# Two transformer layers on eight cores: the order in which each engine walks the programs' steps, laid anew

## The edit

The five lists are replaced by five others. The set of steps is the same, each program still takes its own steps in its own order, and no instruction, buffer, semaphore or wait differs; what differs is how the programs' steps are interleaved in each engine's queue. The diff, cut to the whole list of scalar and the starts, ends or transitions of the others (about 40 lines of each list):

```diff
--- before.py
+++ after.py
@@ -1770,215 +1770,184 @@
 ORDERS = {
+    "sync": one_by_one(
+        "score1 12, attention0 3, weigh1 1, project0 1, score1 4, prep1 1, loads 1, project0 2, turns0 1, project0 1, "
+        "attention1 1, prep1 3, prep0 4, tail 4, prep0 5, weigh0 37, network 37, project0 1, network 48, attention1 "
+        "3, prep1 1, project0 1, prep1 1, turns1 2, project0 1, turns1 10, weigh1 26, turns0 13, attention0 2, "
+        "project0 1, attention0 1, score0 6, turns0 3, network 4, project0 3, weigh1 16, project1 2, project0 1, "
+        "prep1 2, project1 1, score0 4, project0 3, weigh1 1, turns1 4, project0 2, tail 2, score1 1, score0 1, "
+        "weigh0 1, score0 2, weigh0 2, attention0 2, project0 2, attention0 1, prep1 1, attention1 1, attention0 1, "
...
+        "project1 2, attention0 1, project1 1, network 1, project1 2, weigh0 1, project1 4, attention1 1, attention0 "
+        "2, attention1 1, project1 4, attention1 4, project1 1, attention1 1, loads 1, attention0 1, project1 2, "
+        "attention0 1, project1 1, attention1 1, project1 4, attention1 1, attention0 2, project1 4, gated4 1, "
+        "attention1 4, weigh1 1, project1 1, attention1 3, project1 1, attention1 6, attention0 1, attention1 19, "
+        "prep0 1, loads 1, prep0 9, gated0 1, prep0 1, gated0 5, prep0 8, gated0 2, prep0 2, gated1 1, gated0 1, "
+        "prep0 2, gated1 1, prep0 2, gated1 1, gated0 1, gated1 1, prep0 1, gated1 1, prep0 2, gated1 1, gated0 1, "
...
     "tensor": one_by_one(
-        "project0 1, network 3, project0 1, network 1, project0 8, network 3, project0 3, network 1, project0 4, "
-        "attention0 2, network 1, attention0 2, loads 1, attention0 3, prep1 1, attention0 1, project0 1, weigh1 1, "
-        "loads 1, attention0 1, project0 1, attention0 1, project0 2, attention0 2, project0 2, attention0 1, "
...
-        "gated6 2, gated7 1, gated0 1, gated6 1, gated7 1, gated6 2, gated7 1, gated6 3, gated7 3, prep1 1, gated7 3, "
-        "gated6 1, gated7 5, gated5 2"),
+        "loads 1, project0 1, network 1, weigh1 1, network 1, loads 2, prep0 1, network 1, project0 1, network 1, "
+        "project0 1, network 1, project0 2, gated0 1, project0 1, prep0 1, project0 3, network 1, project0 1, "
...
+        "score1 1, gated5 2, weigh1 2, gated6 2, gated5 1, score1 1, weigh1 1, gated5 1, weigh1 1, gated5 3, weigh1 "
+        "1, gated6 1, weigh1 1, gated6 1, prep1 1, weigh1 3, gated6 1, weigh1 1, gated6 3, gated7 3, gated6 1, gated7 "
+        "1, gated6 1, gated7 1, gated6 2, gated7 1, gated6 1, gated7 2, gated6 1, gated7 6"),
     "vector": one_by_one(
-        "project0 6, network 2, turns1 2, network 1, project0 1, network 1, turns1 1, network 1, turns1 2, turns0 5, "
-        "turns1 1, attention0 1, turns0 5, turns1 2, project0 1, loads 1, network 1, weigh1 1, turns1 1, score0 1, "
-        "network 1, project0 3, network 1, turns1 1, turns0 1, network 2, project0 2, weigh0 1, project0 2, loads 1, "
...
-        "gated5 1, gated6 1, weigh1 1, gated6 3, gated7 1, gated6 1, gated7 1, gated6 2, gated7 2, gated6 1, gated7 2, "
-        "gated6 1, gated7 8"),
+        "turns0 1, loads 2, weigh0 1, attention0 1, weigh1 1, attention1 1, loads 1, project0 1, network 1, project0 "
+        "2, network 3, project0 3, turns0 1, project0 2, turns0 1, project0 1, network 3, turns0 2, score0 1, network "
+        "2, project0 1, weigh0 1, turns0 3, project0 1, turns0 1, project0 1, network 1, project0 4, attention0 5, "
...
+        "2, gated6 1, weigh1 1, gated6 5, gated7 1, gated6 1, gated7 3, gated6 2, gated7 2, gated6 1, gated7 4, "
+        "gated6 1, gated7 4"),
     "scalar": one_by_one(
-        "project0 2, gated6 2, project0 5, tail 1, gated1 1, gated5 1, tail 2, network 1, tail 1, project0 1, "
-        "network 1, project0 1, network 1, attention1 1, project0 1, network 2, attention1 1, attention0 1, network 2, "
-        "project0 3, attention0 2, project0 1, attention0 2, gated3 1, attention0 1, network 1, project0 1, network 1, "
-        "project0 1, network 1, project0 2, attention1 1, project0 1, tail 1, gated3 1, attention0 1, loads 1, "
-        "gated5 1, attention0 3, project0 1, attention0 1, attention1 1, attention0 1, project0 1, attention0 1, "
-        "project0 3, attention0 1, project0 4, attention0 5, project0 1, attention0 1, attention1 1, project0 1, "
-        "attention0 1, project0 1, attention1 1, project0 1, attention0 6, loads 1, attention0 3, project0 1, "
-        "attention0 1, gated2 1, attention0 2, network 3, attention0 1, network 1, gated7 2, network 1, attention0 1, "
-        "network 2, attention0 1, network 1, turns1 1, attention0 1, network 1, score0 1, attention0 1, network 4, "
-        "attention0 2, network 5, attention0 2, loads 1, network 9, attention0 1, network 3, attention0 1, network 6, "
-        "attention0 1, network 4, attention0 1, network 1, gated1 1, network 1, attention0 3, project1 1, network 11, "
-        "tail 1, project1 1, network 2, project1 2, network 1, tail 2, project1 1, network 1, tail 1, network 3, "
-        "project1 6, network 8, tail 1, weigh0 1, project1 1, network 2, project1 1, tail 1, project1 1, network 1, "
-        "project1 1, network 2, project1 1, network 8, attention1 3, network 3, project1 1, attention1 2, tail 1, "
-        "project1 1, attention1 1, project1 3, attention1 1, weigh1 1, project1 2, attention1 1, project1 2, "
-        "attention1 1, turns0 1, attention1 1, project1 1, prep0 1, project1 1, attention1 1, project1 3, "
-        "attention1 4, project1 2, attention1 5, prep0 1, attention1 3, prep0 2, score1 1, attention1 2, prep0 2, "
-        "attention1 4, prep0 1, attention1 2, prep0 4, attention1 1, turns0 1, attention1 1, prep0 1, attention1 1, "
-        "prep0 1, attention1 3, turns0 1, prep0 1, score0 1, attention1 3, gated2 1, turns0 1, prep0 2, score0 1, "
-        "attention1 1, project1 1, turns0 1, attention1 1, prep0 1, attention1 1, weigh0 1, prep0 1, score0 1, "
-        "weigh0 1, prep0 2, weigh0 1, turns0 1, weigh0 2, prep0 1, weigh0 1, prep0 1, score0 1, turns0 1, gated0 1, "
-        "prep0 1, turns0 1, score0 1, weigh0 1, turns0 1, weigh0 1, prep0 1, score0 1, weigh0 3, gated0 1, prep0 1, "
-        "gated4 1, score0 1, prep0 1, gated0 1, prep0 3, weigh0 2, turns0 1, prep0 1, weigh0 1, turns0 1, score0 1, "
-        "prep0 1, turns0 1, weigh0 1, score0 1, prep0 1, weigh0 1, gated0 1, weigh0 1, score0 1, weigh0 1, prep0 1, "
-        "turns0 1, weigh0 1, gated0 2, weigh0 1, prep0 1, weigh0 1, gated0 1, weigh0 1, gated0 1, weigh0 1, gated0 2, "
-        "prep0 1, prep1 1, score0 1, turns0 1, weigh0 1, prep1 1, gated0 2, score0 1, weigh0 1, turns0 1, weigh0 1, "
-        "prep1 1, score0 1, weigh0 1, prep1 1, weigh0 2, gated1 1, turns0 1, weigh0 1, prep1 1, weigh0 1, prep1 1, "
-        "weigh0 2, score0 1, gated1 1, weigh0 1, gated1 1, prep1 1, gated1 1, turns0 1, gated1 2, prep1 1, gated1 2, "
-        "prep1 1, gated1 1, score0 1, prep1 2, turns1 1, weigh0 1, gated2 1, turns1 1, prep1 1, score0 1, weigh0 1, "
-        "gated2 1, turns1 1, weigh0 2, prep1 1, weigh0 2, prep1 1, weigh0 1, prep0 1, score1 1, prep1 1, turns1 1, "
-        "weigh0 1, gated2 1, weigh1 1, gated2 1, weigh0 2, gated2 2, prep0 1, gated2 1, score1 1, prep1 5, gated2 1, "
-        "score1 1, turns1 1, weigh1 1, prep1 1, score1 1, prep1 1, turns1 1, gated3 1, weigh1 1, prep1 1, gated4 1, "
-        "weigh1 3, gated3 1, gated4 1, prep1 1, weigh1 1, score1 1, turns1 1, gated3 1, weigh1 2, prep1 1, gated2 1, "
-        "turns1 1, gated3 5, weigh1 3, score1 1, prep1 4, weigh1 1, score1 1, turns1 1, prep1 1, weigh1 1, turns1 1, "
-        "score1 1, weigh1 1, gated4 1, turns1 1, gated4 1, prep1 1, score1 1, gated4 1, prep1 1, weigh1 1, gated4 1, "
-        "weigh1 2, gated4 1, prep1 1, weigh1 1, turns1 1, score1 1, turns1 1, weigh1 2, gated4 1, weigh1 2, prep1 2, "
-        "gated4 2, prep1 1, score1 1, turns1 1, weigh1 1, score1 1, weigh1 1, turns1 1, gated3 1, weigh1 1, prep1 1, "
-        "weigh1 2, score1 1, weigh1 1, gated5 2, turns1 1, gated5 1, weigh1 5, gated5 2, score1 1, gated5 1, score1 1, "
-        "weigh1 1, gated5 1, weigh1 3, score1 1, weigh1 2, gated5 1, gated6 1, weigh1 1, gated5 1, weigh1 1, gated4 1, "
-        "gated6 1, gated4 1, weigh1 1, gated6 1, weigh1 1, gated6 3, gated5 3, gated6 1, gated7 1, gated6 2, gated7 2, "
-        "gated6 1, gated7 1, gated6 2, gated4 2, gated7 8"),
+        "loads 1, gated2 1, score1 1, loads 1, weigh0 1, project0 3, gated3 1, gated6 1, project0 1, gated7 1, "
+        "attention1 3, attention0 5, gated3 1, project0 1, attention1 1, project0 1, attention1 1, network 1, "
+        "project0 1, gated5 1, network 1, project0 1, tail 1, attention1 1, project0 1, gated2 1, project0 1, gated6 "
+        "1, network 4, gated1 1, network 2, project0 1, network 2, attention0 1, project0 2, turns0 1, project0 3, "
```

(73 more changed lines are left out.)

## What the kernel has to compute

```
x = layernorm(x + attention0(x))         # 16 heads of 8, rotary, softmax over 256 keys
x = layernorm(x + ffn0(x))               # silu(x W1 s1) * (x W2 s2); gelu(. H1 s); gelu(. H2 s); . W3 s3 (hidden 512)
x = layernorm(x + attention1(x))         # 16 heads of 8, head mask, biases
x = layernorm(x + local(x))
# local(x): two layers of
#   h = shift_token(x); q, k, v = h @ wqkv (8 heads of 64); q, k l2-normalised, scaled, rotary
#   x = x + (attention in windows of 64 over this and the window before) @ wo
#   h = layernorm(shift_token(x)) * g + b; a, g = h @ w1 + b1; x = x + (a * gelu(g)) @ w2 + b2
```

## Baseline

| | before |
|---|---|
| time, median of 3 (range) | 459.85 us (459.3 to 459.95) |
| span of the profiled execution, slowest core (others) | 459.0 us (454.8 to 458.0) |
| TensorE matmul busy | 380.6 us, 83% |
| VectorE busy | 334.3 us, 73% |
| ScalarE busy | 295.7 us, 64% |
| GpSimd busy | 194.3 us, 42% |
| mean granted TensorE clock | 0.964 |
| ScalarE table loads from 225 us on | 7 at L1640 (gelu) and 6 at L1398 (exp), 1283 ns each |

### One profiled run, no edit

The page is one execution under the profiler, slowest core; times in us unless marked ns, Lnnn a source line. Parts: engine busy times, 40 slices in busy tenths (PEclk is TensorE's granted clock), DMA queues, the critical chain, the costliest instruction groups (busy, mean ns, idle before and its releaser), DMA issues. The chain is left out here.

```text
span 459.0 us, 10216 instructions; the slowest of 8 cores (454.8 to 459.0 us)
## 1 busy us (share of the span) xinstructions
PE 380.6 (83%) x3624; PEld 259.8 (57%) x3624; DVE 334.3 (73%) x750; ACT 295.7 (64%) x601; POOL 194.3 (42%) x291
## 2 busy tenths in 40 slices
PE   3579677799988897848789988998989999998863
PEld 2324343357865675424345665777877777776752
DVE  6397988674146444676997979999989899865653
ACT  1425576685336422655767778898998898978621
POOL 1997431110012201221176668691859393820220
PEclk9999999899999999788999999999999999999975
DMA  7930220000001201452001033100020101010000
GB/s 202 235 90 21 65 74 3 3 3 1 1 1 38 72 1 36 133 115 59 20 1 27 2 99 100 36 2 14 5 56 4 36 2 38 1 37 25 1 23 24
DMA packets 26708, 19.62 MB, mean 43 GB/s; under 512 B 4225, under 2 KB 23298, under 8 KB 26658
## 3 DMA queue, kind: packets, MB, share of 16 engines
q1 hardware_dynamic: 26658, 18.97, 16.4%
HBM read 8.54 MB, written 0.52 MB: 20 GB/s over the span
## 5 line engine op out<-in xcount | busy, mean ns | idle before, releaser
L588 DVE TENSOR_REDUCE attention_row_max<-psum 128x2 f32<-128x512 f32 x128 | 81.3, 683 | 28.2 <-PE psum L490 27.3
L619 ACT ACTIVATE attention_prob<-psum 128x512 f32<-128x512 f32 x128 | 70.0, 596 | 29.3 <-PE psum L495 28.7
L490 PE MATMUL psum<-attention_k_stack,attention_q_stack 64*128 64x256 bf16 x256 | 47.8, 301 | 26.5 <-DVE attention_row_max L588 14.3
L1447 POOL TENSOR_TENSOR local_qk<-local_terms 128x256 f32<-128x256 f32 x64 | 47.3, 760 | 21.3 <-DVE local_terms L1266 21.1
L1459 POOL TENSOR_TENSOR local_rlength<-local_length_held,base_minus_half 128x8 f32<-128x8 f32 x32 | 54.5, 1702 | 2.7
L1398 ACT ACTIVATE local_prob_q<-psum,local_bias,local_rlength 128x128 f32<-128x128 f32 x128 | 48.3, 463 | 5.3 <-DVE local_bias L1303 4.9
L490 PEld LDWEIGHTS psum<-attention_k_stack,attention_q_stack 64*128 64x128 bf16 x256 | 15.9, 98 | 60.3 <-DVE attention_row_max L588 37.5
L85 PE MATMUL psum<-local_w_qkv_parts,local_shifted_parts 128*128 128x512 f32 x144 | 45.6, 426 | 1.6 <-DVE local_terms L1266 0.9
L85 PE MATMUL psum<-network_hid,network_h_parts 128*128 128x512 f32 x192 | 46.6, 396 | 0.0
L495 PE MATMUL psum<-attention_q_stack,attention_k_stack 64*128 64x256 bf16 x256 | 43.8, 288 | 0.8 <-ACT attention_prob L619 0.7
L1266 DVE TENSOR_TENSOR local_terms<-psum,local_rotary 128x512 f32<-128x512 f32 x64 | 40.9, 680 | 0.2 <-ACT local_squares L1353 0.2
(11 more groups left out here) (189 smaller groups left out, 939.6 us busy)
## 6 DMA issues: line engine op xcount, KB each, us to landing
attention_q_stack<-attention_qk_part SPq DMA_DIRECT2D x48, 64.0 KB, 2.0
attention_k_stack<-attention_qk_part SPq DMA_DIRECT2D x48, 64.0 KB, 2.0
local_v_middle<-local_v SPq DMA_DIRECT2D x12, 132.0 KB, 2.4
local_w_qkv<-in_local_w_qkv SPq DMA_DIRECT2D x2, 768.0 KB, 9.3
network_whole<-in_ffn_h SPq DMA_DIRECT2D x1, 1024.0 KB, 8.3
network_hid<-in_ffn_h SPq DMA_DIRECT2D x1, 1024.0 KB, 12.0
gated_w<-in_gated_w SPq DMA_DIRECT2D x2, 384.0 KB, 3.4
local_v_middle<-local_late_v SPq DMA_DIRECT2D x4, 132.0 KB, 2.5
```

The source lines that it names most:

```text
L490: return nc.tensor.matmul(self.scores_q[e][:, qt, :], q[first:first + GROUP_ROWS, u, P * qt:P * qt + P], k[first:first + GROUP_ROWS, u, :] ...
L588: nc.vector.tensor_reduce(self.row_max[(n + 1) % 2][:, :, 2 * u + e], self.scores_q[e], AX.X, ALU.max).then_inc(self.max_found, 1)
L619: nc.scalar.activation(self.prob[u % 4][:, e, :, :], self.scores_k[e], ACT.Exp, scale=float(HD) ** -0.5).then_inc(self.exp_done, 1)
L1447: nc.gpsimd.tensor_tensor(to[:, :, e, :], own[:, :, e, :], other[:, :, 1 - e, :], ALU.add).then_inc(self.added, 1)
```

## Measured

The edit cost 1.5% of the run time.

The new interleave is slower: 467.48 us, the median of four runs (465.69 to 469.46), beside 459.9 us for the kernel before, run again beside it (four runs, 459.3 to 462.83). The ratio is 1.0154, with a 95% interval of 1.012 to 1.0188. The profiled execution took 469.46 us; its slowest core spans 467.5 us and the others 460.9 to 463.3 us, where the cores of before spanned 454.8 to 459.0 us. So a typical core lost about 5 us, and the slowest one lost more. The work is unchanged: the head of the page after differs from before by 2.4 us of TensorE, 5.3 us of VectorE and 1.3 us of each of the other two, and ScalarE still loads its tables seven and six times.

What follows compares the result with a forecast made beforehand. The prediction took the work as the same, so that only waits between engines could change. From 459.85 us, minus 3 us for the passage behind the feed-forward, plus 0.5 us at the start, gave 457.4 us, range 451.5 to 462.5 us.

Steps and rivals of the forecast that it cites:

- The step on the start: At the start, GpSimd splits the first batch's maxima about 3.5 us later; 0.5 us let through: plus 0.5 us.
- The step on the passage behind the feed-forward: First feed-forward to second attention's last batch: 1.5 us from ScalarE's shared wait, 1.5 us from earlier stacks: minus 3 us.
- The rest is noise of a microsecond or two: Everywhere else in the kernel: the remaining reordering was taken as noise of a microsecond or two either way.
- The strongest way to the other side: Start: late maxima hold TensorE, all 3.5 us reach the attention, later passage gains nothing: 463.3 us; chance of slower 0.35.

## Afterwards

### Why the prediction of a gain was wrong

The prediction was 457.4 us with a range of 451.5 to 462.5 us; the kernel took 467.48 us (ratio 1.0154), outside the range and on the other side. The loss has two parts of about the same size: with the new order up to 222 us alone the kernel took 1.0058 of the time before, with the new order from there on 1.0067. The main cause of the first part is a loss at the very start, which the prediction looked at and priced for the wrong instruction, and it is the largest loss that a single small move reproduces. In the second part more than half of what is lost in the passage into the local attentions is a swap of two neighbours, which the prediction counted as noise.

**The main cause: two subtractions of GpSimd laid ahead keep VectorE waiting at the start, 2.3 us.** VectorE scales the network's weights before it takes the first row maxima. In the new order GpSimd works on two subtractions of 1.25 us each directly behind its memsets, without the instruction that came next before. The first scaling, 128x4 elements, then took 4.21 us instead of 1.98, and ended 1.2 us later; of the four products of the weights behind it (128x128 elements, two inputs), which before had all ended with it, two were left over and ran beside GpSimd's next instruction, the sum of the second batch's q and k, up to 26.08 us. The first row maxima came at 27.14 instead of 25.16 us on the core that was read, and TensorE, which had begun its first scores at 23.16 us, stood for 4.11 us before the next ones. With these two subtractions moved and nothing else changed the kernel took 1.0066 (1.0038 to 1.0093) of the time before, and of the 2.3 us at the first row maxima 2.1 us were still there at the last gated sum. That is the largest single part of the measured 1.0154, and it is shown by the run of that move. The sum of q and k, which this move makes 1.2 us later too, is not what delays TensorE: its wait ended with a row maximum, and its scores then stayed 2.0 us late. That VectorE is held by GpSimd's instructions and not by its data is read from the ends: in the new kernel and in the one with the move alone the scaling ended at 24.49 us, though its last input had come at 20.27 us in the one and at 20.98 us in the other, and the memsets and subtractions ran without a gap up to 24.43 us.

The Trainium skill, page "SBUF — State Buffer", section "Who interferes with whom", says that VectorE and GpSimd share a pair of ports as an exclusive lock, that tensor_scalar in a two-port mode can need it, and that the loser blocks fully for the whole instruction of the other. The trace agrees in kind: the short scaling ended only as an instruction of GpSimd ended. In length it goes further: the scaling sat out the rest of a memset and two whole subtractions, and not one instruction. No run here changed what the instructions read or write, so that it is this port is argued and not shown.

**The step on the start: the late splitting of the maxima, plus 0.5 us.** The prediction saw that GpSimd splits the first maxima behind one more subtraction and two memsets, 3.5 us later. That came true: 3.4 us on the median of the cores. It cost little, as was said: TensorE waited 0.60 us for it. What failed is that this was taken for the only effect of GpSimd's new order: in place of the 0.5 us the start cost 2.3 us. The question "who waits for this result" was asked of one instruction, and the question "who is held by GpSimd's longer row" of none. TensorE's timeline after, core 5:

```profile
35.26 0.39 PE L478 MATMUL psum<-base_ident_bf,attention_max_part 128*32 128x128 bf16 x2 [0.60 <-POOL attention_max_part L655]
```

**The step on the passage behind the feed-forward: minus 3 us.** The prediction counted 1.5 us for a wait of ScalarE that is shared and 1.5 us for earlier stacks of q and k. The instructions moved as foretold: the last k projection runs ahead of the rounding of the local weights, and the second split of the last batch came 4.5 us earlier on the typical core. Nothing was gained: the lag to before was 2.0 us at 181 us and 2.4 us at 222 us. The step that failed is from "earlier" to "earlier for those who wait". It looked at the last batch alone. TensorE's longest wait here is for the batch ahead of it, and the new lists lay that batch's k projection and splits behind scores and exponentials. Its first split by ScalarE, core 6, before and then after (on the median of the cores it is 3.8 us later):

```profile
188.99 0.62 ACT L389 CAST attention_qk_part<-attention_qk 128x512 bf16<-128x512 f32 x1
```

```profile
193.03 0.62 ACT L389 CAST attention_qk_part<-attention_qk 128x512 bf16<-128x512 f32 x1
```

SyncE waits for this split and then issues the DMAs of the stacks one behind the other. SyncE's timeline on core 6, before:

```profile
189.64 0.64 SPq L275 DMA_DIRECT2D attention_q_stack<-attention_no_max  x1
...
197.88 0.64 SPq L444 DMA_DIRECT2D attention_q_stack<-attention_max_rows  x1
198.56 0.54 SPq L279 DMA_DIRECT2D attention_q_stack<-attention_qk_part  x1
199.14 0.60 SPq L279 DMA_DIRECT2D attention_k_stack<-attention_qk_part  x1
```

And after:

```profile
193.67 0.64 SPq L275 DMA_DIRECT2D attention_q_stack<-attention_no_max  x1
...
202.15 0.60 SPq L279 DMA_DIRECT2D attention_q_stack<-attention_qk_part  x1
202.79 0.60 SPq L279 DMA_DIRECT2D attention_k_stack<-attention_qk_part  x1
203.43 0.63 SPq L444 DMA_DIRECT2D attention_q_stack<-attention_max_rows  x1
```

The series begins 4.0 us later, its last DMA is issued 4.3 us later (203.43 instead of 199.14 us), and TensorE goes on 4.2 us later. Its longest wait for data here was 1.23 us before and is 4.41 us after (its timeline, core 6, before and then after):

```profile
201.39 0.27 PE L490 MATMUL psum<-attention_k_stack,attention_q_stack 64*128 64x256 bf16 x1 [1.23 <-DMA attention_k_stack<-attention_qk_part]
```

```profile
205.59 0.37 PE L490 MATMUL psum<-attention_k_stack,attention_q_stack 64*128 64x256 bf16 x1 [4.41 <-DMA attention_q_stack<-attention_max_rows]
```

The name in brackets misleads here. In the new list the DMA of the rows of maxima (L444) stands behind the last two of the stacks and not ahead of them, but TensorE's program waits for all of them before the same step of scores, so their order among themselves changes nothing; that the whole series is late does.

On the typical core the lag shrank from 2.0 us at 184 us to 0.0 us at 189 us, as the scores now go ahead of this projection, stood at 3.3 us at 202 us, behind the late stacks, and at 2.4 us at 222 us. The other kernel with all lists new up to there shows the same moves (3.2, 1.2, 5.0 and 4.0 us). That account is read from the traces; no run exchanged this stretch alone. Together its gains and losses come to about nothing: the kernel with all five lists new up to 222 us took 1.0058 of the time before, no more than the one with the two subtractions alone (1.0066).

**"The rest is noise of a microsecond or two": 1.6 to 3 us at one place, but not noise.** In the new list of ScalarE the copy of the last batch's attention output stands ahead of the first four local exponentials. Its matmul is the end of a long chain, so the exponentials wait: from the squares ahead of them to the exponentials it is 0.73 us before and 3.85 us after, and TensorE, which needs their banks, stands. With this one pair swapped in the kernel before, the local attention behind it came 1.6 us later on five cores and 2.7 us later on three, and the kernel took 1.0025 of the time (1.0002 to 1.0047). With the whole new order between 222 and 310 us it came 2.9 to 3.0 us later on six of the eight cores, and the ratio was 1.0036 (1.0011 to 1.0060). So the pair is more than half of the loss of that passage. The rest goes with the copy's matmul, which comes another 1.1 us later behind the squares when all lists are new; which move does that was not tried.

**What held.** The tables were loaded seven and six times as foretold, and with the new order in the last quarter alone the ratio was 1.0003.

**What stays open.** At the last gated sum the run of the start is 2.1 us late and that of the passage 1.6 us, together 3.7 of the 5.0 us by which a typical core is later. The median of the slowest cores differs by 7.6 us. The measured ratios of the two parts, 1.0066 and 1.0036, give 1.0102 and not 1.0154. What lies between them (0.5%, about 2.4 us) is about as large as the error of these ratios and isn't assigned. The first half leaves nothing over; the second took 1.0067 of the time, so a further loss, if it is real, may lie between 310 and 390 us, a stretch that no run exchanged alone. The strongest way to the other side had named 463.3 us and the late maxima; its time was nearer than the forecast, but that is luck: the late maxima cost almost nothing.

### What to carry to other kernels

When only the order changes, follow each queue at the places where its neighbour is something that waits long, and ask two questions of every instruction that was moved ahead: does it wait for a later result than what now stands behind it, and, if it is GpSimd's, does it lengthen a row that an instruction of VectorE has to sit out. A producer moved ahead is worth something only where the wait that ends last is for it, so look at what the waiting engine's program waits for, all of it; the name in brackets is only the one that came last. And where one batch's producer moves ahead, look whose moved back. Interleaves of several engines are one object: half of one (a single engine's list in one passage) cost 3.2 to 3.3% where the whole cost 0.4%, so parts are best cut by time, across all engines, and the single suspects then swapped one pair at a time. Compare each core with itself over a short stretch: here a loss stood out to 0.1 us that the median times of whole runs show only to some 1 us.

### What the runs showed of the hardware that was not expected

A short instruction of VectorE can wait through several instructions of GpSimd in a row, not just through the one that runs as it is issued. In the new kernel the scaling of 128x4 elements (L876) began at 20.27 us by its record; the memset that ran then ended at 22.01 us, and two subtractions of 1.25 us followed; the scaling ended at 24.49 us. On a core of before where it began at 20.07 us, it lay through the rest of one memset and through the whole of the next (to 23.65 us) and ended at 23.68 us. In each of these, and on every core of both kernels, it ended as GpSimd's sum of q and k (L417) began; why there, and not at the seams before, no run here shows. The records show no gap at that place either (the subtraction ends at 24.46 us, the sum starts at 24.43 us). So the price of such a meeting is set by how long GpSimd's row of instructions is, 4.2 us here, and not by the longest of them, 1.8 us.

What follows can be held too. The third of the four 128x128 products behind that scaling (L878) ran from 24.54 to 25.88 us, beside that sum (24.43 to 25.73 us), and the fourth, behind it, took 0.28 us; before, all four had ended with the scaling, within 0.06 us, on all cores.
